# High part of k copied by VectorE instead of ScalarE, and a new order of the low parts in a macaron transformer block

### Which function is being tuned?

```python
def _L0_attn_ref(x, w_q, w_k, w_v, w_o):        # x: (16, 256, 128), 16 heads of 64
    scale = 1.0 / jnp.sqrt(jnp.asarray(D_K, dtype=jnp.float32))
    q = jnp.einsum('bsd,hdk->bhsk', x, w_q)
    k = jnp.einsum('bsd,hdk->bhsk', x, w_k)
    v = jnp.einsum('bsd,hdk->bhsk', x, w_v)
    scores = jnp.einsum('bhqk,bhmk->bhqm', q, k) * scale
    weights = jax.nn.softmax(scores, axis=-1)
    z = jnp.einsum('bhqm,bhmk->bhqk', weights, v)
    ...
    z = jnp.einsum('bse,ed->bsd', z, w_o)
    return x + z

x = x + 0.5 * _L0_ffn_ref(_layernorm(x, axis=-1), ...)
x = x + _L0_attn_ref(_layernorm(x, axis=-1), ...)
x = x + 0.5 * _L0_ffn_ref(_layernorm(x, axis=-1), ...)
```

### Which lines change?

The copy that makes the high part of k is moved from ScalarE (`k_copy`) to VectorE (`k_high`), with the same waits. On VectorE it stands between the reciprocals of the two units of a step. The low parts now both stand behind the odd copy of the first unit (`probT_odd`), that of k first; before, that of q stood ahead of the odd copy and that of k behind it.

```diff
@@ -772,13 +772,6 @@
                     act.wait_ge(scores_ps, 4 * k)
                 nc.scalar.activation(qTh[:], q_bank(b, s)[:], ACT.Copy).then_inc(q_hi, 1)
 
-            def k_copy(b, s):
-                k = step_of(b, s)
-                act.wait_ge(k_ps, k + 1)
-                if not is_step0(b, s):
-                    act.wait_ge(scores_ps, 4 * k)
-                nc.scalar.activation(kTh[:], k_bank(b, s)[:], ACT.Copy).then_inc(k_hi, 1)
-
             def exps(b, u, h):
                 g = at(b, u)
                 act.wait_ge(bias_ready, 2 * g + h + 1)
@@ -834,10 +827,8 @@
                                 exps(b, 2 * s + i, h)
                             if is_step0(b, s) and i == 0:
                                 q_copy(0, 1)
-                                k_copy(0, 1)
                     if valid(nb) and not is_step0(b, s):
                         q_copy(nb, ns)
-                        k_copy(nb, ns)
                     if valid(tb):
                         probT_even(tb, 2 * ts)
                     if valid(zb):
@@ -890,7 +881,6 @@
                 act.wait_ge(first_yT, h + 1)
                 nc.scalar.activation(yTh[0][:, h * SEQ:(h + 1) * SEQ], bank[:, 0:SEQ], ACT.Copy).then_inc(first_hi, 1)
             q_copy(0, 0)
-            k_copy(0, 0)
             v_copy(0, 0)
             v_copy(0, 1)
             run(batch, tail)
@@ -985,6 +975,13 @@
                 if not is_step0(b, s):
                     dve.wait_ge(scores_ps, 4 * k)
                 nc.vector.tensor_tensor(qTl[:], q_bank(b, s)[:], qTh[:].bitcast(F32), ALU.subtract).then_inc(q_lo, 1)
+
+            def k_high(b, s):
+                k = step_of(b, s)
+                dve.wait_ge(k_ps, k + 1)
+                if not is_step0(b, s):
+                    dve.wait_ge(scores_ps, 4 * k)
+                nc.vector.tensor_copy(kTh[:], k_bank(b, s)[:]).then_inc(k_hi, 1)
 
             def k_low(b, s):
                 k = step_of(b, s)
@@ -1057,17 +1054,18 @@
                         route_weight(dve, 1, b - 1)
                     if valid(b):
                         inverse_sums(b, 2 * s)
+                    if valid(nb):
+                        k_high(nb, ns)
                     if is_step0(b, s):
+                        k_low(0, 1)
                         q_low(0, 1)
-                        k_low(0, 1)
                     if valid(b):
                         inverse_sums(b, 2 * s + 1)
-                    if valid(nb) and not is_step0(b, s):
-                        q_low(nb, ns)
                     if valid(tb):
                         probT_odd(tb, 2 * ts)
                     if valid(nb) and not is_step0(b, s):
                         k_low(nb, ns)
+                        q_low(nb, ns)
                     if valid(zb):
                         z_low(zb, zs)
                     if s == 2 and valid(b + 1):
@@ -1148,8 +1146,9 @@
                 half = slice(h * SEQ, (h + 1) * SEQ)
                 nc.vector.tensor_tensor(yTl[0][:, half], bank[:, 0:SEQ], yTh[0][:, half].bitcast(F32),
                                         ALU.subtract).then_inc([first_lo, yT_lo][h], 1)
+            k_high(0, 0)
+            k_low(0, 0)
             q_low(0, 0)
-            k_low(0, 0)
             run(batch, tail)
             experts(1, lambda E: dve_expert_in(dve, E), lambda E: None, lambda E: dve_expert_out(dve, E))
```

### Where does the old version spend its time?

The page is one execution under the profiler, slowest core; times in us unless marked ns, Lnnn a source line. Parts: engine busy times, 40 slices in busy tenths (PEclk is TensorE's granted clock), DMA queues, the critical chain, the costliest instruction groups (busy, mean ns, idle before and its releaser), DMA issues.

```text
span 735.9 us, 16019 instructions
## 1 busy us (share of the span) xinstructions
PE 685.0 (93%) x5506; PEld 539.7 (73%) x5506; DVE 523.4 (71%) x1394; ACT 526.2 (72%) x1601; POOL 372.3 (51%) x254
## 2 busy tenths in 40 slices
PE   5881998999999999999999999999999999999893
PEld 3840976777777777777777777777777777786493
DVE  6870535867888788778878787888778777875351
ACT  2660325798888888887888888888888888884131
POOL 4676352445444474646446654644474546444243
PEclk9565899899999999999999999999999999999897
DMA  9972250000000000010001000100000000000230
GB/s 257 322 245 65 69 175 16 16 15 2 1 1 1 28 33 2 1 31 31 1 1 48 6 1 2 38 2 1 17 10 1 2 16 7 1 2 19 75 87 26
DMA packets 37519, 30.78 MB, mean 42 GB/s; under 512 B 3994, under 2 KB 34413, under 8 KB 37440
## 3 DMA queue, kind: packets, MB, share of 16 engines
q1 hardware_dynamic: 32192, 23.14, 10.9%
q0 software_dynamic: 4096, 5.94, 2.4%
q10 hardware_dynamic: 1152, 0.69, 0.3%
HBM read 15.40 MB, written 18.97 MB: 47 GB/s over the span
## 4 chain that ended last, share of the span: by engine, by line
PE 79%; POOL 5%; DVE 5%; issue 4%; DMA 4%; ACT 2%; POOLq 0%; DVEq 0%; SPq 0%; ACTq 0%
PE Z L1295 15%; PE PT L1267 15%; PE SC L1252 13%; PE SC L1235 6%; PE SC L1236 4%; PE SC L1237 4%; POOL disp L364 4%; PE PJ L1309 2%; PE PJ L1313 2%; PE PJ L1310 2%; PE SC L1275 2%; PE SC L1277 2%; PE SC L1276 2%; PE PJ L425 2%; ACT shared L790 2%
## 5 line engine op out<-in xcount | busy, mean ns | idle before, releaser
L665 POOL TENSOR_TENSOR shared<-shared,rsum 128x1024 f32<-128x1024 f32 x128 | 239.9, 1894 | 211.6 <-DVE rsum L1006 211.6
L790 ACT ACTIVATE shared<-SC,nbias 128x256 f32<-128x256 f32 x512 | 234.7, 481 | 67.1 <-DVE nbias L997 67.1
L997 DVE TENSOR_REDUCE nbias<-SC 128x2 f32<-128x512 f32 x256 | 160.3, 684 | 9.6 <-PE SC L1252 8.7
L1267 PEld LDWEIGHTS PT<-ident,shared 128*128 128x128 f32 x1008 | 117.4, 141 | 20.3 <-issue 5.0
L1267 PE MATMUL PT<-ident,shared 128*128 128x128 f32 x1008 | 131.5, 274 | 0.0
L790 ACT ACTIVATION_READ_ACCUMULATOR shared<-SC,nbias 128x1 f32 x512 | 109.2, 213 | 0.0
L1013 DVE COPY X<-PT 128x512 f32<-128x512 f32 x125 | 85.4, 683 | 5.1 <-PE PT L1267 5.0
L800 ACT ACTIVATE X<-PT 128x512 f32<-128x512 f32 x125 | 80.0, 640 | 11.6 <-PE PT L1267 11.6
L1252 PE MATMUL SC<-kTh,qTh 64*128 64x256 f32 x512 | 79.5, 306 | 0.4 <-DVE yTl L979 0.2
L1006 DVE RECIPROCAL rsum<-sums 128x4 f32<-128x4 f32 x128 | 22.7, 177 | 73.4 <-ACT shared L790 73.4
L1252 PE MATMUL SC<-kTh,qTl 64*128 64x256 f32 x512 | 72.8, 280 | 0.0
(11 more groups left out here) (230 smaller groups left out, 1443.6 us busy)
## 6 DMA issues: line engine op xcount, KB each, us to landing
disp<-empty SPq DMA_DIRECT2D x8, 516.0 KB, 6.6
wqk<-disp SPq DMA_DIRECT2D x12, 258.0 KB, 2.8
X<-in_x_dram SPq DMA_DIRECT2D x4, 512.0 KB, 7.7
ewo<-in_wo_dram SPq DMA_DIRECT2D x8, 256.0 KB, 7.7
x_dram<-shared SPq DMA_DIRECT2D x4, 512.0 KB
X<-in_wi_dram SPq DMA_DIRECT2D x8, 256.0 KB, 6.5
shared<-x_dram SPq DMA_DIRECT2D x8, 256.0 KB, 3.1
out_dram<-r_row SPq DMA_DIRECT2D x7, 256.0 KB, 2.5
```

Source lines behind the costliest of these rows:

```text
L665: nc.gpsimd.tensor_tensor(v, v, bc(rsum[q][:], SEQ), ALU.mult).then_inc(prob_ready, 1)
L790: ins = nc.scalar.activation(prob[u % 4][:, h, c, :], SC[u % 2][h][:, c * SEQ:(c + 1) * SEQ], ACT.Exp, bias=nbias[u % 4][:, k:k + 1], accu ...
L997: nc.vector.tensor_reduce(nbias[u % 4][:, 2 * h:2 * h + 2], SC[u % 2][h][:].rearrange("p (c k) -> p c k", c=2), AX.X, ALU.max, negate=True ...
L1267: ins = nc.tensor.transpose(banks[h][:, j * SEQ + c * P:j * SEQ + (c + 1) * P], prob[u % 4][:, h, c, j * P:(j + 1) * P], ident[:])
```

### How long did it take before?

| what | value |
|---|---|
| time, median of 3 runs | 738.69 us (737.77 to 740.9) |
| the profiled execution: time, span | 737.66 us, 735.9 us |
| PE busy | 685.0 us (93%) |
| DVE busy | 523.4 us (71%) |
| ACT busy | 526.2 us (72%) |
| POOL busy | 372.3 us (51%) |
| ACT idle ahead of the exponentials, waiting for the maxima of DVE | 67.1 us in total |
| high part of q on ACT, low part of q waits for it | 21.0 us of DVE idle in total |
| chain that ended last | PE 79%, POOL 5%, DVE 5%, issue 4%, DMA 4%, ACT 2% |

### What was predicted before the run?

The prediction took TensorE to set the pace in attention, unchanged in some sixty steps; 0.3 to 0.7 us gained near the end, perhaps again near the first steps, against up to 0.7 us lost at the start: -0.5 us, 738.2 us, range 735.5 to 740.5.

### Faster or slower?

The edit hardly moved the run time (-0.38%).

| | before | after |
|---|---|---|
| time, median | 738.74 us (22 runs) | 735.93 us (22 runs) |
| ratio, 95% interval | | 0.9962 (0.9951 to 0.9973) |
| the profiled execution: time, span | 737.66, 735.9 us | 736.67, 734.9 us |

The kernel became 2.8 us faster (by the interval 2.0 to 3.6 us). From the page of after: busy time by engine, the chain that ended last by engine, and three groups of instructions (busy, mean of one, idle time ahead of them and what ended it).

The account below looks back on a forecast made before the run.

Parts of the forecast that it names:

- the sum of -0.5 us: Whole kernel: gains near the last steps less the cost at the start, -0.5 us, within 1 us either way.
- nothing moves on TensorE in some sixty steps: Attention's plain steps: VectorE's last low part ends where it ended before, so TensorE gains or loses nothing.
- its own wait for the maxima: ScalarE in attention: the time spared by losing the copy falls into this wait, 67.1 us in total.
- VectorE has room for the copy: Plain step: VectorE idles until 397.04 us; the copy lies at about 396.7 to 397.4 us, second reciprocal slips 0.4 us.
- The way to slower: VectorE's queue outgrows 0.35 us of slack; 0.1 us beyond, in about 62 steps, costs 6 us, giving 744.5 us.
- The gain of 0.3 to 0.7 us at the last step but one: The odd copy at 655.21 us no longer waits behind q's low part (0.57 us), gaining 0.3 to 0.7 us.
- The loss at the very start: First steps: VectorE's copy of k comes ahead of both low parts, costing up to 0.7 us.

### Why was the prediction right in its range and missed the cause?

- Forecast: 738.2 us, no change over 0.5%. Measured: 735.93 us, 2.8 us or 0.38% faster. The time lies in the range of 735.5 to 740.5 us, but the sum of -0.5 us within 1 us was too small, and the direction was right for another reason than the one given.
- **The step that failed: "nothing moves on TensorE in some sixty steps", with what ScalarE is spared lost in its own wait for the maxima.** In thirteen of the steps it moves TensorE. The main cause of the gain is that ScalarE, without the copy of k, reaches the even copy of the transposed probabilities 0.48 us sooner: TensorE had waited for it before it could write the next transposes into the bank, in the second and fifth step of nearly every batch, and these steps fell from 8.38 to 8.25 and 8.24 us, 1.7 us in thirteen of them. With a copy of the same size put back on ScalarE, and all else of the change left in, they took 8.41 us and the kernel 739.79 us. The prediction looked at one reader, the scores, in one step, the first of a batch; there no gap stands ahead of the transposes in either kernel (0.23 us from start to start). It did not ask who waits for ScalarE's next copies in the other steps. Nor did the spared time fall into the wait for the maxima: that one rose by 4.7 us in total (67.1 to 71.8 us), and ScalarE's wait for the transposes, which the prediction didn't name, by 19.8 us (11.6 to 31.4 us).
- The new order is the smaller part: alone it left the kernel at 738.77 us, and without it the moved copy brought 1.3 of 1.9 us in the loop. There VectorE's last low part was ready only 0.10 us ahead of the scores, and they waited for it.
- That VectorE has room for the copy was right: it lies between the end of the projection of k (395.39 us) and the second reciprocal (396.04 us), and the last low part is still 0.26 us ahead of the scores. The way to slower, that VectorE's queue outgrows its slack, did not come with the new order; with the old one it did, at 0.03 to 0.05 us a step in the thirteen steps.
- The gain of 0.3 to 0.7 us at the last step but one did not come. That step takes 8.44 us before and after. The odd copy does start 0.53 us sooner, behind no low part any more, but the low part of q was not saved, only put behind it. The queue as a whole is no shorter: the maxima at its end, through which the chain goes on, start 1.52 us behind the last scores, before 1.44 us.
- The loss at the very start, up to 0.7 us, was there and mostly paid back: from the first projection of q to the first scores 3.12 us before and 3.73 us after, but the first step then took 6.03 instead of 6.50 us, since one copy less stands between its exponentials. Together +0.14 us.
- What stays open: the loop explains 1.9 us, the interval of the gain runs from 2.0 to 3.6 us. The rest may be the fall of the clock at 126 to 134 us, if the timed runs of the changed kernel meet it less often. Where it came, the step was 1.1 us longer (9.07 against 7.97 us), though a part of this can be ScalarE's copy, and 0.6 us longer with the first two steps alone put back (8.56 us). The timed runs give no sign of it: their granted clock over the whole span is 0.953 in the mean, both in 35 runs of the kernel before and in 22 of the changed one (in the two profiles it is 0.950 with the fall and 0.954 without). Two changed kernels were timed that differ only in the first two steps, and they took 735.93 and 735.56 us, so nothing in the first steps alone is shown to matter.
- The single profiles differ by only 1.0 us of span although the last scores come 2.29 us sooner (654.74 against 657.03 us): from there to the end that one execution of after took 80.16 us, and before 78.87 us, in a stage that the change doesn't touch.

### What carries over to other kernels?

An engine that is never on the chain of waits can still hold the engine that is: look at the first job behind the one that is taken away, and at who waits for it, in every kind of step and not in one. Where records of the bounding engine overlap, read the distances from start to start; a step that is 0.13 us longer than its neighbours for no work of its own can hide such a wait, and it counts as often as the step comes. Moving a copy to the engine that waits costs nothing as long as its last product still comes before its reader does: here 0.26 us ahead was enough, and with the old order 0.10 us was not.

### What did the runs show of the hardware that was not expected?

TensorE's clock in the first steps of the attention is not the same from trace to trace. In the stretch from 126 to 134 us the changed kernel was granted 1.00 in the mean, and a kernel with the same work up to an added copy on ScalarE at 134.14 us was granted 0.79, with a fall from 2.4 to 1.2 GHz in it, behind an idle stretch of TensorE of 1.85 us in both. At the lower level (1.2 GHz, in the trace of before) products of 512 columns followed one another every 0.43 us instead of 0.23 us. A single trace of such a stretch is no measure of a change.
